# Layer 1 experts of a two-layer convolution and mixture-of-experts kernel, regrouped into two-bank operations

## What was changed

Layer 1 gets 128-row chunks (5 full ones and a tail of 42 rows). The tails of both up weights are stacked in one block of 128 rows, so 11 blocks replace 12. The chunks go in three units of two: a unit's products lie in two neighbouring PSUM banks, three such pairs take turns, and Silu, multiply, high and low parts are 1024 wide for the first two units. In the third unit Silu and the high part are 1024 wide too, the multiply is two operations of 512; its low part is 512 wide on POOL for the full chunk, and on VectorE for the tail, written into rows 0 to 41 of the high part so that one matmul takes both. Rows come from HBM by a transposing DMA, with the indices in a second DMA, and the turning on TensorE and the copy on ScalarE are gone. Scales are one for each weight tensor. The preparation of the weights is rewritten to suit.

```diff
+class WideLayer(Layer):
+    def __init__(self, *args):
+        super().__init__(*args)
+        self.units = 3
+        self.blocks = 2 * (self.K - 1) + 1
+        self.stk = self.blocks * 2 * P
+        self.res = self.K * C
+        self.tail = self.sizes[-1]
+        self.span = self.R * (self.K - 1)
+        self.gap = C
-L1 = Layer("ffn1", 8, 682, 512, 4, 114, 1, 4, (1, 4), 1e-9)
+L1 = WideLayer("ffn1", 8, 682, 512, 4, 128, 1, 4, (1, 4), 1e-9)
...
+        duo = [PSB[:, i * 1024:(i + 1) * 1024] for i in range(3)]
 
...
+        def low_wide(eng, i, p, part):
+            l = L1
+            if part == "tail":
+                out, s = slice(0, l.tail), slice(l.gap, l.gap + l.tail)
+                cols = slice(l.S, 2 * l.S)
+                high, dst = HHW[p][s, cols], HHW[p][out, cols]
+            else:
+                s = slice(0, P)
+                cols = {"both": slice(0, 2 * l.S), "first": slice(0, l.S), "second": slice(l.S, 2 * l.S)}[part]
+                high, dst = HHW[p][s, cols], HLOW[p][s, cols]
+            eng.wait_ge(sem("hidden_high"), unit_event(i, p))
+            return eng.tensor_tensor(dst, HIDW[p][s, cols], high, ALU.subtract)
...
+                    if l is L1:
+                        sp.dma_start_transpose(XSW[v].rearrange("p (o s) -> p o s", o=1),
+                                               tokens_v[bass.ds(place * l.S, l.S), 0:2 * C]).then_inc(sem(f"{t}_loaded{v}"), 16)
+                        sp.dma_start(IDS[:, v * l.QS:(v + 1) * l.QS],
+                                     ids_v[bass.ds(place, 1), :, :, C:C + 1].rearrange("i p q w -> (i p) (q w)"),
+                                     allow_slow_non_contiguous=True).then_inc(sem(f"{t}_loaded{v}"), 16)
+                        return
                     sp.dma_start(RIN[t][v], rows_v[bass.ds(place, 1), :, :, :].rearrange("i p q w -> (i p) q w"))\
...
+                def wide_tile(i, v):
+                    if not isinstance(i, int) or i >= 1:
+                        low_wide(pool, i - 1, 2, "first").then_inc(sem("pool_low"), 1)
+                    if not isinstance(i, int) or i >= 2:
+                        scatter(i - 2, (v - 2) % l.ring, 0)
+                    if not isinstance(i, int) or i >= 2:
+                        scatter(i - 2, (v - 2) % l.ring, 1)
...
+                places = {(0, 0): 0, (0, 1): 1, (1, 0): 2, (1, 1): 0, (2, 0): 1, (2, 1): 2}
+                def chunks(p, w):
+                    if p < 2:
+                        return [2 * (2 * p) + w, 2 * (2 * p + 1) + w]
+                    return [8, 10] if w == 0 else [9]
+                def up(i, v, p, w, e):
+                    if (p, w) == (0, 0):
+                        pe.wait_ge(sem(f"{t}_loaded{v}"), loads(l, i, v))
+                        after(pe, "hidden", unit_event(i, -2))
+                    elif p == 0 or (p, w) == (1, 0):
+                        pe.wait_ge(sem("hidden"), unit_event(i, -1))
+                    elif (p, w) == (2, 0):
+                        pe.wait_ge(sem("hidden"), unit_event(i, 0))
+                    else:
+                        pe.wait_ge(sem("silu"), unit_event(i, p - 1))
+                    for h, n in enumerate(chunks(p, w)):
+                        for part in range(2):
+                            m = pe.matmul(duo[places[p, w]][:, h * l.S:(h + 1) * l.S],
+                                          WSTK[:, bass.ds(e * l.stk + (2 * n + part) * P, P)],
+                                          XSW[v], start=(part == 0), stop=(part == 1))
+                    m.then_inc(sem(f"up{w}"), 1)
+                def down(i, v, p):
+                    if p == 0:
+                        after(pe, "y_ready", tile_event(l, i - 1))
+                    pe.wait_ge(sem("hidden_low"), unit_lows(i, p))
+                    if p == 2:
+                        pe.wait_ge(sem("pool_low"), pool_lows(i, p))
+                    for h in range(2):
+                        k = 2 * p + h
+                        last = k == l.K - 1
+                        r = l.gap + l.tail if last else P
+                        w = RB[t][v][0:r, k * C:(k + 1) * C].bitcast(F16)
+                        for q in range(l.QS):
+                            at = slice(h * l.S + q * P, h * l.S + (q + 1) * P)
+                            for part in ((HHW,) if last else (HHW, HLOW)):
+                                m = pe.matmul(ps[6 + v % 2][:, q * P:(q + 1) * P], part[p][0:r, at], w,
+                                              start=(k == 0 and q == 0 and part is HHW),
+                                              stop=last, skip_group_check=True)
+                    m.then_inc(sem("down_step"), 1)
+                def expert(i):
+                    return pe.value_load(EOT[0:1, bass.ds(i, 1)], min_val=0, max_val=l.E - 1)
+                def tile(i, v, e, following):
+                    upcoming = None
+                    back = None if isinstance(i, int) and i == 0 else (i - 1, (v - 1) % l.ring)
+                    up(i, v, 0, 0, e)
+                    up(i, v, 0, 1, e)
+                    if back:
+                        down(*back, 1)
+                    up(i, v, 1, 0, e)
+                    up(i, v, 1, 1, e)
+                    if back:
+                        down(*back, 2)
+                    up(i, v, 2, 0, e)
+                    up(i, v, 2, 1, e)
+                    if following:
+                        upcoming = expert(i + 1)
+                    down(i, v, 0)
+                    return upcoming
...
+                def silu(i, v, p):
+                    b = (v * l.units + p) % 2
+                    act.wait_ge(sem("up0"), unit_event(i, p))
+                    after(act, "hidden", unit_event(i, p - 2))
+                    act.activation(SILW[b], duo[(0, 2, 1)[p]], ACT.Silu, scale=SCL[:, 11:12]).then_inc(sem("silu"), 1)
+                def high(i, v, p):
+                    act.wait_ge(sem("hidden"), unit_event(i, p))
+                    after(act, "down_step", unit_event(i - 1, p))
+                    act.activation(HHW[p], HIDW[p], ACT.Copy).then_inc(sem("hidden_high"), 1)
+                def output(i, v):
+                    act.wait_ge(sem("down_step"), unit_event(i, 2))
+                    after(act, f"{t}_scattered{v}", (i - v) * (16 // l.ring) * l.QS)
+                    act.activation(YG[t][v], down_out(l, v)[:, :, 0, :], ACT.Copy, scale=SCL[:, 13:14]).then_inc(sem("y_high"), 1)
+                def tile(i, v):
+                    back = None if isinstance(i, int) and i == 0 else (i - 1, (v - 1) % l.ring)
+                    if back:
+                        high(*back, 2)
+                    silu(i, v, 0)
+                    high(i, v, 0)
+                    silu(i, v, 1)
+                    if back:
+                        output(*back)
+                    silu(i, v, 2)
+                    high(i, v, 1)
...
+                def route_words(i, v):
+                    dve.wait_ge(sem(f"{t}_loaded{v}"), loads(l, i, v))
+                    after(dve, f"{t}_scattered{v}", (i - v) * (16 // l.ring) * l.QS)
+                    dve.tensor_scalar(DI[t][v], IDS[:, v * l.QS:(v + 1) * l.QS], -1.0, float(TRASH), ALU.mult, ALU.add)\
+                        .then_inc(sem("route_taken"), 1)
+                def join(i, v):
+                    dve.wait_ge(sem("y_high"), tile_event(l, i + 1))
+                    dve.scalar_tensor_tensor(YG[t][v], down_out(l, v)[:, :, 1, :], SCL[:, 13:14], YG[t][v],
+                                             ALU.mult, ALU.add).then_inc(sem("y_ready"), 1)
+                def hidden(i, v, p):
+                    b = (v * l.units + p) % 2
+                    dve.wait_ge(sem("up1"), unit_event(i, p))
+                    dve.wait_ge(sem("silu"), unit_event(i, p))
+                    if not isinstance(i, int) or i >= 1:
+                        dve.wait_ge(sem("hidden_low"), unit_lows(i - 1, p))
+                        if p == 2:
+                            dve.wait_ge(sem("pool_low"), pool_lows(i - 1, p))
+                    src = duo[(1, 0, 2)[p]]
+                    if p < 2:
+                        dve.scalar_tensor_tensor(HIDW[p], src, SCL[:, 12:13], SILW[b], ALU.mult, ALU.mult)\
+                            .then_inc(sem("hidden"), 1)
+                    else:
+                        dve.scalar_tensor_tensor(HIDW[p][:, 0:l.S], src[:, 0:l.S], SCL[:, 12:13], SILW[b][:, 0:l.S],
+                                                 ALU.mult, ALU.mult)
+                        rows, cols = slice(l.gap, l.gap + l.tail), slice(l.S, 2 * l.S)
+                        dve.scalar_tensor_tensor(HIDW[p][rows, cols], duo[1][rows, cols], SCL[rows, 12:13],
+                                                 SILW[b][0:l.tail, cols], ALU.mult, ALU.mult).then_inc(sem("hidden"), 1)
+                def low(i, p):
+                    low_wide(dve, i, p, ("both", "both", "tail")[p]).then_inc(sem("hidden_low"), 1)
+                def tile(i, v):
```

(175 more changed lines are left out.)

66 lines of the change are left out of this document (58 added, 8 removed).

## The program it belongs to

```python
flat = x.reshape(-1, C)
logits = flat @ router_w.T
probs = jax.nn.softmax(logits, axis=-1)
topk_probs, topk_idx = jax.lax.top_k(probs, TOP_K)      # TOP_K = 2
topk_probs = topk_probs / (jnp.sum(topk_probs, axis=-1, keepdims=True) + 1e-09)
...
h1 = jnp.einsum('nc,ehc->neh', flat, w1)                # E = 8, H = 682, C = 64
h3 = jnp.einsum('nc,ehc->neh', flat, w3)
h = jax.nn.silu(h1) * h3
y = jnp.einsum('neh,ech->nec', h, w2)
out = jnp.einsum('ne,nec->nc', gates, y)
```

## The kernel as it stood

| what | value |
|---|---|
| time, median of 3 runs | 1630.53 us (1629.77 to 1631.95) |
| span of the profiled execution | 1628.9 us |
| layer 1 experts, first to last tile | about 1105 to 1577 us |
| TensorE, VectorE, ScalarE, POOL busy, whole span | 62%, 60%, 48%, 65% |
| TensorE busy at 1080 to 1100 us, ahead of the experts | 0 us |
| DMA share in the experts | 0.17 |
| route words (TENSOR_SCALAR on VectorE), 128x4 | 0.17 us |
| ScalarE end to the start of the VectorE multiply that waited (timeline, at 1304.67) | 0.19 us |
| POOL indirect scatter, each | 1.0 us |
| POOL low part of 114x512 | 1.16 us |

### Profiler output for the unedited kernel

The page is one execution under the profiler, slowest core; times in us unless marked ns, Lnnn a source line. Parts: engine busy times, 40 slices in busy tenths (PEclk is TensorE's granted clock), DMA queues, the critical chain, the costliest instruction groups (busy, mean ns, idle before and its releaser), DMA issues.

```text
span 1628.9 us, 31021 instructions
## 1 busy us (share of the span) xinstructions
PE 1017.4 (62%) x7248; PEld 687.2 (42%) x7249; DVE 977.8 (60%) x1940; ACT 789.6 (48%) x1493; POOL 1058.6 (65%) x1061
## 2 busy tenths in 40 slices
PE   6685343110267777736955512208999999999975
PEld 1343232010144334415544411205777777777754
DVE  5667756630154444436755525506888888888865
ACT  2231222130265555530222213408999999999960
POOL 5000777777577777775247777874777777777774
PEclk9897556555565555558955555558999999999998
DMA  4000000310122222206000042111111111111108
GB/s 88 4 0 0 23 25 26 72 47 26 37 72 65 64 65 62 61 24 159 0 15 27 26 105 75 33 34 39 56 54 55 56 50 55 57 55 57 57 16 237
DMA packets 125554, 84.73 MB, mean 52 GB/s; under 512 B 50812, under 2 KB 110342, under 8 KB 125504
## 3 DMA queue, kind: packets, MB, share of 16 engines
q1 hardware_dynamic: 98320, 57.71, 13.7%
q0 software_dynamic: 26944, 25.97, 5.2%
q10 hardware_dynamic: 240, 0.44, 0.1%
HBM read 37.32 MB, written 33.33 MB: 43 GB/s over the span
## 4 chain that ended last, share of the span: by engine, by line
PE 39%; POOL 32%; issue 16%; DVE 5%; DMA 4%; SPq 2%; ACT 1%; POOLq 0%; DVEq 0%; ACTq 0%
POOL rows_ffn L516 25%; PE bank L804 18%; PE bank L820 9%; POOL y_ffn L539 7%; PE bank L678 5%; DMA y_ffn<-A,DIS 2%; SPq L444 1%; PE bank L793 1%; DMA B<-y_ffn 1%; PE bank L875 1%; PE bank L597 1%; PE bank L603 1%; PE bank L648 1%; PE bank L640 1%; PE bank L611 1%
## 5 line engine op out<-in xcount | busy, mean ns | idle before, releaser
L516 POOL DMA_INDIRECT rows_ffn<-ROWS,IDX x392 | 407.3, 1039 | 289.0 <-DVE IDX L1414 167.7
L539 POOL DMA_INDIRECT y_ffn<-A,DIS x450 | 446.2, 992 | 151.7 <-issue 114.8
L804 PE MATMUL bank<-XS,WSTK 128*114 128x512 f16 (+2 forms) x1796 | 462.2, 387 | 54.9 <-DVE A L1556 46.1
L1556 DVE SCALAR_TENSOR_TENSOR A<-bank,FB,A 114x512 f32<-114x512 f32 (+2 forms) x449 | 306.2, 682 | 201.5 <-ACT A L1066 104.1
L1066 ACT ACTIVATE A<-bank,FB 114x512 f32<-114x512 f32 (+2 forms) x449 | 284.4, 633 | 41.4 <-issue 15.4
L820 PE MATMUL bank<-FB,A 114*128 114x128 f16 (+2 forms) x3140 | 273.2, 230 | 6.1 <-DVE A L1545 4.9
L1074 ACT ACTIVATE A<-A 114x512 f16<-114x512 f32 (+2 forms) x449 | 256.3, 571 | 36.8 <-DVE A L1556 36.4
L804 PEld LDWEIGHTS bank<-XS,WSTK 128*114 (+2 forms) x1796 | 208.3, 126 | 147.8 <-issue 83.7
L820 PEld LDWEIGHTS bank<-FB,A 114*128 114x128 f16 (+2 forms) x3140 | 217.8, 102 | 76.2 <-issue 17.8
L211 DVE TENSOR_TENSOR A<-A 128x256 f16<-128x256 f32 (+2 forms) x337 | 202.3, 600 | 21.5 <-ACT A L1074 21.1
L793 PE MATMUL bank<-ident,RINS 128*128 128x128 f16 x450 | 63.7, 254 | 183.2 <-DMA RINS<-rows_ffn 150.5
(11 more groups left out here) (221 smaller groups left out, 1164.7 us busy)
## 6 DMA issues: line engine op xcount, KB each, us to landing
FB<-RES SPq DMA_DIRECT2D x56, 198.5 KB
RINS<-rows_ffn SPq DMA_DIRECT2D x113, 65.0 KB
RINS<-rows_ffn SPq DMA_DIRECT2D x56, 130.0 KB
y_ffn<-A,DIS POOLq DMA_INDIRECT x450, 2.2
rows_ffn<-ROWS,IDX POOLq DMA_INDIRECT x392, 2.2
A<-y_ffn SPq DMA_DIRECT2D x10, 512.0 KB, 7.3
B<-y_ffn SPq DMA_DIRECT2D x10, 512.0 KB, 7.2
FB<-RES SPq DMA_DIRECT2D x113, 33.5 KB
```

Of the source, the lines that this page charges most:

```text
L516: pool.indirect_dma_start(scr[t], bass.IndirectOffsetOnAxis(ap=IDX[:, k, n:n + 1], axis=0), ROWS[:, n, :], None).then_inc(sem(f"{t}_dispat ...
L539: pool.indirect_dma_start(ybuf[t], bass.IndirectOffsetOnAxis(ap=DI[t][v][:, q:q + 1], axis=0), YG[t][v][:, q, :], None, bounds_check=TOPK ...
L804: m = pe.matmul(ps[1 + 2 * w + parity(u, k)][0:l.sizes[k], 0:l.S], WSTK[:, bass.ds(e * l.stk + ((w * l.K + k) * 2 + part) * l.R, l.sizes[k])],
L1556: dve.scalar_tensor_tensor(HID[c % RING][0:r, 0:l.S], ps[3 + b][0:r, 0:l.S], RB[t][v][0:r, l.K * C + l.K + k:l.K * C + l.K + k + 1], SIL[b ...
```

## Measured

Change in run time: +3.8%.

The changed kernel takes 1694.31 us (median of 4, 1691.92 to 1696.22), the kernel before beside it 1631.24 us; the ratio is 1.0385, with a 95% interval of 1.037 to 1.040. It is 63 us slower. The profiled execution has a span of 1690.2 us, against 1628.9.

A forecast was written before the change was run, and what follows sets the result against it. The prediction took mutual waits of VectorE and ScalarE to bound the tile at about 9.2 us, 0.87 more than before; 56 tiles add 49 us, less 2 us for the start, giving 1677 us, range 1648 to 1702.

The forecast's parts named there:

- That TensorE set the pace before, and not after: Layer 1 experts: TensorE busy 99.07 of 100 us before; its work falls 11%, but VectorE and ScalarE then wait for each other.
- its clock did not fall in the new gaps: Layer 1 experts: a fall of TensorE's clock in its new gaps would make the kernel much slower; no size given.
- The prices of the 1024-wide operations: Layer 1 experts, extrapolated from 256- and 512-wide rows: multiply 1.28 us, high part 1.04, Silu 1.10, low part about 1.23.
- The stand behind high part 0: VectorE, between multiply 0 and low part 0: stands over a microsecond, with only 0.17 us route words to fill it.
- The tile's time: One layer 1 expert tile, from the preceding third multiply's end: about 9.2 us, 0.87 more than before.
- The start: Before the layer 1 experts: weight preparation has slack under POOL's row dispatch, lost turning shortens the start; 2 us off.
- The sum: Whole kernel: 56 tiles add 49 us, the start takes off 2 us, giving 1677 us.
- The strongest counter-case: Layer 1 experts: waits overlap more, TensorE's smaller work sets the pace, 52 us less, 1578 us; chance of faster 0.11.

## Afterwards

### Why the prediction was right, and where it was off

**The main cause** of the 63 us is the order of the instructions. Each engine works in a fixed order, and in the new one VectorE's low part 0 comes right behind multiply 0, while the ScalarE copy between them (high part 0) can start only when the multiply ends; Silu 1, whose matmuls are done by then, stands behind that copy. With the same instructions and three pairs of them exchanged (Silu 1 and multiply 1 ahead of high and low part 0, an up product ahead of a down step that waits for a low part) the kernel took 1629.03 us, as much as the kernel before. The first two exchanges alone gave 1649.12 us; the third alone was not run. From the first up product to the end of the last output the experts took 473.8 us before, 546.1 us in the changed kernel and 482.3 us with the three exchanges, so these gave back 64 of 72 us; the rest is covered by a start about 10 us earlier.

**A second cause overlaps with the first**: VectorE's low part of the tail runs against POOL's low part. With POOL's left out alone the kernel took 1653.51 us, 41 us less. The two gains don't add, as both lie in one chain.

**That TensorE set the pace before, and not after.** Right. It was busy for 99 of 100 us before and for 82 after. Its saved columns bought nothing, and its clock did not fall in the new gaps: the granted clock was 1.00 both times.

**The prices of the 1024-wide operations**, drawn from 256- and 512-wide ones: 1.28 us forecast for the multiply and 1.279 measured, 1.04 and 1.057 for the high part, 1.10 and 1.102 for Silu, 1.23 and 1.242 for the low part. Right. This is why a trace by hand of one tile could work.

**The stand behind high part 0**, in which VectorE waits for ScalarE's copy of what it has just multiplied. Forecast as over a microsecond with only the 0.17 us route words to fill it; the trace has 1.05 us of idle plus the 0.16 us of route words in every tile. Right.

**The tile's time.** This step was mis-sized: 9.2 us forecast, 9.57 to 9.60 measured, so 1.2 us more than before and not 0.87. The forecast's own steps, added up, give 9.4 us and not 9.2 (6.14, then 1.28, 0.48 and twice 0.75). It gave no reason for the 0.2 us less that it put down, but the trace bears them out: neighbours on VectorE start up to 0.08 us before the one ahead ends, and from the end of low part 0 to the end of the last multiply it is 3.02 us. The miss lies elsewhere. Counted from the end of the preceding third multiply, the forecast let multiply 0 begin at 2.3 us, waiting for Silu 0. It began at 2.87, behind the tail's low part, which took 1.61 us; the forecast left room for about 0.69. That operation subtracts two operands in SBUF just as POOL's low part, again two operands in SBUF, is under way; it ended 0.55 us after POOL's. With POOL's low part left out it took 0.686 us and the kernel 1653.51 us; with its output sent to its own rows instead, 1.611 us and 1692.75 us. The forecast had the two side by side in time and did not ask whether they could run at once. The Trainium skill, page "SBUF — State Buffer", section "Who interferes with whom", says that a VectorE instruction with two SBUF inputs contends with a POOL instruction that reads SBUF, and that whoever comes first holds the other off. The trace agrees: 0.69 us alone, 1.61 us beside POOL's 1.15, which had started first (at 1300.14, where VectorE came to the tail at about 1300.23). No run varied where the inputs lie.

**The start.** Forecast 2 us earlier, for the lost turning; the first up matmul started at 1095.4 us and not 1105.2. This term was mis-sized as well, and for another reason. The turning had cost 1.4 us (from 1103.85 to 1105.21 on TensorE and ScalarE), but the transposing DMA and the one for the indices took about as much longer: from the first load's issue to the first up matmul it was 3.7 us before (from 1101.53) and 3.6 after (from 1091.81). What moved the start is POOL's row dispatch, whose last transfer was issued at 1089.5 us and not 1099.1. The forecast called the weight preparation slack under that dispatch, but it slows the dispatch. POOL's timeline of the kernel before, its longest indirect DMAs (most take 0.96 us):

```profile
995.09 7.14 POOL L516 DMA_INDIRECT rows_ffn<-ROWS,IDX  x1 [0.30 <-issue]
...
1031.29 3.91 POOL L516 DMA_INDIRECT rows_ffn<-ROWS,IDX  x1 [0.30 <-issue]
1035.50 3.09 POOL L516 DMA_INDIRECT rows_ffn<-ROWS,IDX  x1 [0.30 <-issue]
...
1044.15 3.89 POOL L516 DMA_INDIRECT rows_ffn<-ROWS,IDX  x1 [0.31 <-issue]
...
1050.88 3.35 POOL L516 DMA_INDIRECT rows_ffn<-ROWS,IDX  x1 [0.30 <-issue]
```

and VectorE's, at the same times:

```profile
994.84 6.56 DVE L1485 TENSOR_TENSOR B<-B,RINS 114x6144 f32<-114x6144 f32 x1
...
1031.01 6.75 DVE L1509 TENSOR_TENSOR PAD<-PAD,RINS 114x3072 f32<-114x3072 f32 x2
...
1043.86 3.36 DVE L1526 TENSOR_TENSOR PAD<-PAD,EXPV 114x3072 f32<-114x3072 f32 x1
1050.05 3.36 DVE L1529 TENSOR_TENSOR RES<-PAD,RES 114x3072 f16<-114x3072 f32 x1 [2.83 <-ACT RES L1049]
```

Each long issue lies on a VectorE pass with two inputs in SBUF. The reduction at 1037.80 (3.35 us), with one input, stretched none. Over 950 to 1060 us the issues over 1.1 us add 16.7 us to POOL before (six of them, 22.5 less 6 x 0.96) and 7.9 us after (four, 11.75 less 4 x 0.96), where three of the four passes of 3.4 us are gone and the longest takes 6.03 us. The difference of 8.8 us is nearly all of the 9.7 by which dispatch ends earlier. That it is this contention is read from the two traces; no run isolated it.

**The sum.** 56 tiles at 1.18 us more are 66 us and not the 49 of the forecast, so that term was 17 us short. Filling and draining the wider units, which the sum left out, cost another 6 us or so (the experts took 72 us longer in all). The start was 8 us too careful. These partly cancel, by luck and not by reasoning, and 1694 stands 17 us above the forecast of 1677, in its range.

**The strongest counter-case,** that the waits overlap and TensorE's smaller work sets the pace at 1578 us, did not come. Even with the three orders exchanged, VectorE's own work (8.35 us a tile) is the bound at 1629.03 us, and with POOL's low part left out as well it is 1618.14 us. VectorE's work was never made smaller: 7.33 us a tile busy before, 8.41 after, of which 0.92 is the contended tail. Before, it had 1.06 us a tile to spare beside TensorE; in the changed kernel its 1.17 us of idle are part of the chain.

### What to carry to other kernels

Before merging operations into wider ones, write down each engine's order for one tile and look for a pair of neighbours on one engine with another engine's step between them: a wide step makes that wait longer (the high part took 1.06 us here, 0.62 when half as wide), and independent work has to stand in it. Gains behind such waits need not add: here leaving out POOL's low part gave 41 us, exchanging Silu 1 and multiply 1 with high and low part 0 gave 45, both together 43, because a third chain of nearly the same length lay behind them; look for the next chain before counting a gain. Count only the work of the engine that will be the bound, and ask of two-input VectorE operations whether POOL touches SBUF meanwhile.

### What was not expected of the hardware

- A VectorE subtraction of 42x512 with both inputs in SBUF took 1.61 us beside a POOL subtraction of 1.15 us, and 0.69 us without it. VectorE multiplies with one input in PSUM were not held up beside POOL in the kernel before; this one took 0.75 us, its mean, though it started during a POOL low part (timeline):

```profile
1304.07 1.15 POOL L211 TENSOR_TENSOR A<-A 114x512 f16<-114x512 f32 x1 [0.54 <-ACT A L1074]
...
1304.86 0.75 DVE L1556 SCALAR_TENSOR_TENSOR A<-bank,FB,A 114x512 f32<-114x512 f32 x1 [0.43 <-ACT A L1066]
```

- POOL's indirect DMAs were stretched when they were issued during a VectorE pass with two SBUF inputs: from 0.96 to 3.1 to 3.9 us by passes of 3.36 us, and to 7.14 us by one of 6.56. In the expert loop of the kernel without POOL's low part an issue stands beside the wide low part like this (timeline):

```profile
1305.06 1.23 DVE L334 TENSOR_TENSOR A<-B,A 128x1024 f16<-128x1024 f32 x1 [1.00 <-ACT A L1290]
...
1305.14 2.00 POOL L605 DMA_INDIRECT y_ffn<-A,DIS  x1 [0.30 <-issue]
```

  Most other issues there took 0.98 us. Who comes first seems to matter: in the changed kernel an issue at 1304.30, 0.02 us after a wide low part began, took its usual 0.97 us. No run isolated this. It cost nothing seen in that loop, since POOL has time to spare.
- A transposing DMA of 512 rows held SyncE's issue for 1.15 us against 0.34 for the plain one, and landed in 2.7 us. With four buffers in turn it delayed no matmul in the steady stretch; at the start it used up what the lost turning saved.
